# Second attention of a two-layer block: queries and keys projected into (channel x slice) partitions

## What was changed

The projection uses a weight matrix per group of eight slices (one dilation's queries, keys or values), with 96 rows and 128 columns in the order channel x slice, and zeros where a slice takes its input from another pair of half images. A group is one or two accumulated matmuls of 512 columns for each of two halves of the tokens, and its result stands in 128 partitions (channel x slice) with 4 groups x 256 pixels in each. Queries and keys are used from the SBUF buffers they are copied into. Values are stored to `vd` from their buffer and loaded with the halo as before. The 0/1 matrix that adds over channels now has four versions, one for each group. The expanded weights are loaded behind the last results of the first mixture of experts, into the arena. The order on VectorE becomes products(2), then products(1) among the softmax of 2, values(2), products(0) among the softmax of 1, values(1), the rest. The term buffers now lie in the value staging, the weights and one free group. The tokens are transposed 96 rows at a time instead of 48.

```diff
+        GROUP = GRP * PIX
+        q_at, k_at, v_at = ([(3 * t + i) * GROUP for i in range(len(DIL))] for t in range(3))
+        q1, k1 = [pixels(at) for at in q_at], [pixels(at) for at in k_at]
+        stage = [[ar(at[i], [2, BT]) for i in range(len(DIL))] for at in (q_at, k_at, v_at)]
-        prod = ar(SPU * PERB, [NN, CHQ, PIX])
-        term = [ar(SPU * PERB - (k + 1) * HD * QPIX, [HD, QPIX]) for k in range(TERMS)]
+        prod = ar(12 * GROUP, [NN, GRP, PIX])
+        wqkv1 = ar(9 * GROUP, [QKV_PARTS, P], KC)
+        term = [ar(at, [HD, QPIX]) for at in [11 * GROUP] + v_at[::-1] + [9 * GROUP, 10 * GROUP]]
+        ORDER = [(2, 0), (2, 1), (2, 2), (1, 0), (1, 1), (1, 2), (0, 0), (0, 1), (0, 2)]
+        def store_v(eng, i):
+            eng.wait_ge(s_("qkv_act"), act_copies((i, 2)))
+            eng.dma_start(vd[i].rearrange("c b g x -> (c b) (g x)"), ar(v_at[i], [GROUP])).then_inc(s_(f"v_out{i}"), 16)
         def load_v(eng, i):
+            src = vd[i].rearrange("c b g x -> (b g) c x")
+            eng.wait_ge(s_(f"v_out{i}"), 16)
...
         def attn1_sync(sp):
-            for b in (7, 6):
-                store_main(sp, b, 0)
...
             sp.wait_ge(s_("edges_clear"), len(edges))
+            for i in LAST_FIRST:
+                store_v(sp, i)
                 load_v(sp, i)
...
         def next_term():
                 if m >= TERMS:
                     v.wait_ge(s_("pv_sum"), m - TERMS + 1)
+                elif m > len(DIL):
+                    v.wait_ge(s_("qkv_mm"), len(ORDER))
+                elif m:
+                    v.wait_ge(s_(f"v_out{len(DIL) - m}"), 16)
...
-            for step in range(QKV_STEPS):
+            for t in range(2):
+                v.wait_ge(s_("qkv_mm"), t + 1)
+                to, of = bank_of((2, t), 1)
                 vec.tensor_copy(to, of).then_inc(s_("qkv_vec"), 1)
             for col in range(3):
                 products(2, col)
-            scores(2)
-            weights(2)
-            values(2)
-            for col in range(3):
-                products(1, col)
-            products(0, 0)
-            scores(1)
-            products(0, 1)
-            weights(1)
-            products(0, 2)
-            values(1)
+            for i in (1, 0):
+                products(i, 0)
+                scores(i + 1)
+                products(i, 1)
+                weights(i + 1)
+                products(i, 2)
+                values(i + 1)
             scores(0)
...
+            def qkv_group(group):
+                i, t = group
+                n = 3 * i + t
+                parts = image_pairs(n)
+                for half in range(2):
+                    for k, pair in enumerate(parts):
+                        image, side = divmod(pair, 2)
+                        src = xnT_v[:, side, half * 2 * BT:(half + 1) * 2 * BT].rearrange("p (g i x) -> p g i x", g=2, i=2)
+                        last = mm(ps[:, bank + half, :].rearrange("p (g x) -> p g x", g=2), wqkv1[:, QKV_FIRST[n] + k, :],
+                                  src[:, :, image, :], start=k == 0, stop=k == len(parts) - 1)
                 last.then_inc(s_("qkv_mm"), 1)
...
+            for group in ORDER[:4]:
+                qkv_group(group)
+            pe.wait_ge(s_("qkv_act"), act_copies((2, 1)))
+            pe.wait_ge(s_("qkv_vec"), 2)
+            qkv_group((1, 1))
             channel_sums(2)
+            pe.wait_ge(s_("qkv_act"), act_copies((2, 2)))
+            qkv_group((1, 2))
+            pe.wait_ge(s_("qkv_act"), act_copies((1, 0)))
+            qkv_group((0, 0))
+            pe.wait_ge(s_("qkv_act"), act_copies((1, 1)))
+            qkv_group((0, 1))
+            pe.wait_ge(s_("qkv_act"), act_copies((1, 2)))
+            channel_sums(1)
+            pe.wait_ge(s_("qkv_act"), act_copies((0, 0)))
+            qkv_group((0, 2))
+            pe.wait_ge(s_("qkv_act"), act_copies((0, 2)))
             neighbour_sums(2)
-            channel_sums(1)
             channel_sums(0)
...
+            for group in ORDER[:5]:
+                copy_group(group)
             copy_scores(2)
+            copy_group((1, 2))
+            copy_group((0, 0))
             exponentials(2)
+            copy_group((0, 1))
+            copy_scores(1)
+            copy_group((0, 2))
+            exponentials(1)
             value_sums(2)
-            copy_scores(1)
-            exponentials(1)
             copy_scores(0)
```

More of the change, by code:

```diff
@@ L71, with image_pairs @@
 SPU = 8
-ROW1 = 64
-ROWS1 = ROW1 + GCH
+def image_pairs(group):
+    return sorted({n // 18 for n in range(group * SPU, (group + 1) * SPU)})
+QKV_FIRST = [sum(len(image_pairs(g)) for g in range(group)) for group in range(3 * len(DIL) + 1)]
+QKV_PARTS = QKV_FIRST[-1]
 E, F, FT = 8, 768, 768 // P
@@ L332, in ln_transpose @@
                 for j in range(TPB):
[L333 to L337, removed]
+                    last = nc.tensor.transpose(ps[0:KC, b % 2 * 2 + k, j * P:(j + 1) * P],
+                                               xn[:, b % 2, j, k * KC:(k + 1) * KC], ident)
             last.then_inc(s_("xn_free"), 1)
@@ L1759, in wait_staged @@
[L1759 to L1775, removed]
@@ new lines, in build, with act_copies, bank_of @@
+        QKV_BANKS = {(2, 0): 4, (2, 1): 6, (2, 2): 0, (1, 0): 2, (1, 1): 4, (1, 2): 0, (0, 0): 2, (0, 1): 4, (0, 2): 2}
+        def act_copies(group):
+            return sum(1 if i == 2 and t < 2 else 2 for i, t in ORDER[:ORDER.index(group) + 1])
+        def bank_of(group, half):
+            return stage[group[1]][group[0]][:, half], ps[:, QKV_BANKS[group] + half, :]
+        def store_v(eng, i):
+            eng.wait_ge(s_("qkv_act"), act_copies((i, 2)))
+            eng.dma_start(vd[i].rearrange("c b g x -> (c b) (g x)"), ar(v_at[i], [GROUP])).then_inc(s_(f"v_out{i}"), 16)
@@ L2320, in layout @@
     wd = i["L1_conv_qkv_w"].T.reshape(GCH, 3 * GCH // HD, HD)
-    o["wqkv1"] = np.zeros((ROWS1, 3 * GCH), f)
-    for j in range(2):
-        for lo, hi in ((0, 3), (3, 9)):
-            o["wqkv1"][j * ROW1:j * ROW1 + GCH, lo * HD:hi * HD] = wd[:, lo:hi].transpose(0, 2, 1).reshape(GCH, -1)
+    o["wqkv1"] = np.zeros((2, GCH, QKV_PARTS, HD, SPU), f)
+    for group in range(3 * len(DIL)):
+        for k, pair in enumerate(image_pairs(group)):
+            for b in range(SPU):
+                n, ob = divmod(group * SPU + b, 9)
+                if n // 2 == pair:
+                    o["wqkv1"][n % 2, :, QKV_FIRST[group] + k, :, b] = wd[:, ob]
+    o["wqkv1"] = o["wqkv1"].reshape(KC, QKV_PARTS, P)
     o["wg0"], o["bg0"] = halves(i["L0_ffn_Wg"]), rows(i["L0_ffn_bg"])
@@ L2378, in halfwords @@
         return np.ascontiguousarray(bits.astype(np.uint16)).view(f)
+    fold = np.zeros((HD, SPU, GRP, SPU, GRP), f)
+    for b in range(SPU):
+        for g in range(GRP):
+            fold[:, b, g, b, g] = 1
     tok16 = np.tile(token + 1, (1, 2))
```

140 lines of the change are left out of this document (32 added, 108 removed).

## The computation

```python
def _forward(x, qkv_w, proj_w, proj_b):          # x: [4, 16, 16, 192], after layer norm
    hd = gd // nd                                # gd = 48, nd = 3, hd = 16
    xg = transpose(x, (0, 3, 1, 2)).reshape(G, B, gd, H, W)
    for g in range(G):
        qkv = einsum('oi,bihw->bohw', qkv_w, xg[g])
        qkv = qkv.reshape(nd, 3, B, gd // 3, H, W)
        for i in range(nd):
            outs.append(_dilate_attention(qkv[i, 0], qkv[i, 1], qkv[i, 2], hd, scale, KSZ, DILATIONS[i]))
    y = stack(outs).reshape(B, H, W, C)
    return y @ proj_w.T + proj_b

def _dilate_attention(q, k, v, head_dim, scale, ksz, dil):
    # q [B, 1 head, 16, L], k and v unfolded to [B, 1, 16, 9 neighbours, L]
    attn = softmax(einsum('bncl,bnckl->bnlk', qr, kp) * scale)
    return einsum('bnlk,bnckl->bnlc', attn, vp)
```

## Where the time went without the edit

| | before |
|---|---|
| median of 3 runs | 815.46 us (808.57 to 816.8) |
| profiled execution | 817.36 us, its span 815.5 us |
| busy over the span | PE 752.2 us (92%), PEld 623.5, DVE 410.0 (50%), ACT 302.7, POOL 374.0 |
| mean granted TensorE clock | 0.958 of full speed |
| DMA | 96.05 MB in 54189 packets, of which 17711 under 512 B |

### Its profile

One profiled execution on the slowest core, in us unless ns is written; L12 is line 12 of the kernel. 1 busy time (PEld: TensorE's weight loads), 2 busy tenths in 40 slices (PEclk: granted clock), 3 DMA queues, 4 the chain that ended last, 5 costly groups with the idle time before them and its releaser, 6 DMA issues.

```text
span 815.5 us, 20059 instructions
## 1 busy us (share of the span) xinstructions
PE 752.2 (92%) x6432; PEld 623.5 (76%) x6433; DVE 410.0 (50%) x982; ACT 302.7 (37%) x876; POOL 374.0 (46%) x764
## 2 busy tenths in 40 slices
PE   7989999999998999999999744969989999999997
PEld 4768888888864999999995522534756999999994
DVE  5345465557647534343424537998276443333413
ACT  2424454555543443342422630101261542424330
POOL 8655443430032677777741140000044777777730
PEclk9796999999999999999999986989999999999999
DMA  8595565565295211111114069400883111111106
GB/s 244 153 224 146 120 153 134 135 155 110 84 363 194 57 53 45 51 48 52 52 38 150 7 199 240 100 12 26 310 320 136 57 45 55 47 56 48 45 17 232
DMA packets 54189, 96.05 MB, mean 118 GB/s; under 512 B 17711, under 2 KB 36884, under 8 KB 54136
## 3 DMA queue, kind: packets, MB, share of 16 engines
q1 hardware_dynamic: 36040, 61.07, 25.3%
q0 software_dynamic: 17520, 33.74, 14.3%
q10 hardware_dynamic: 576, 0.52, 0.2%
HBM read 65.02 MB, written 31.52 MB: 118 GB/s over the span
## 4 chain that ended last, share of the span: by engine, by line
PE 75%; DMA 8%; DVE 8%; POOL 3%; ACT 2%; issue 2%; SPq 1%; DVEq 0%; POOLq 0%; ACTq 0%
PE ps L1539 19%; PE ps L1506 13%; PE ps L1531 7%; PE ps L2053 5%; PE ps L789 4%; PE ps L819 3%; DMA qq<-qkvd 2%; PE ps L839 2%; PE ps L863 2%; PE ps L765 2%; DMA arena<-yd 2%; PE ps L1500 1%; PE ps L905 1%; PE ps L798 1%; PE ps L2083 1%
## 5 line engine op out<-in xcount | busy, mean ns | idle before, releaser
L1593 ACT ACTIVATE arena<-ps,b1s 128x128 f32<-128x128 f32 x468 | 123.9, 419 | 229.0 <-PE ps L1531 228.9
L1539 PE MATMUL ps<-arena 128*128 x936 | 158.6, 328 | 1.2 <-ACT arena L1593 1.2
L1539 PEld LDWEIGHTS ps<-arena 128*128 128x128 f32 x936 | 151.4, 190 | 3.6 <-issue 1.6
L1506 PE MATMUL ps<-xnT 128*128 128x128 f32 x936 | 110.2, 275 | 0.2
L1506 PEld LDWEIGHTS ps<-xnT 128*128 128x128 f32 x936 | 108.7, 192 | 1.2 <-DVE xnT L1390 1.0
L282 POOL TENSOR_TENSOR rstd<-veps,cst 128x4 f32<-128x4 f32 (+1 forms) x12 | 14.9, 1239 | 178.7 <-DVE veps L276 178.6
L636 DVE TENSOR_REDUCE rt<-ps 98x2 f32<-98x392 f32 x96 | 53.0, 563 | 67.0 <-PE ps L819 67.0
L1620 POOL TENSOR_TENSOR credit<-credit 1x1 f32<-1x1 f32 x288 | 63.2, 220 | 36.6 <-PE ps L1501 14.5
L1640 POOL DMA_INDIRECT xnT<-xnd,gcur x72 | 71.8, 997 | 13.2 <-issue 10.0
L1402 DVE COPY xnT<-arena 128x768 f32 x78 | 44.3, 568 | 60.7 <-PE ps L1506 55.5
L1078 ACT ACTIVATE arena<-ps 98x392 f32<-98x392 f32 x96 | 46.7, 499 | 64.3 <-PE ps L839 63.8
(11 more groups left out here) (234 smaller groups left out, 1289.5 us busy)
## 6 DMA issues: line engine op xcount, KB each, us to landing
arena<-in_w SPq DMA_DIRECT2D x16, 576.0 KB, 11.3
arena<-in_w1a SPq DMA_DIRECT2D x16, 384.0 KB, 6.6
arena<-yd SPq DMA_DIRECT2D x8, 768.0 KB, 7.1
kk<-kd SPq DMA_DIRECT2D x48, 96.0 KB
qq<-qd SPq DMA_DIRECT2D x16, 264.0 KB
qq<-qd SPq DMA_DIRECT2D x16, 192.0 KB
arena<-in_w1b SPq DMA_DIRECT2D x16, 192.0 KB, 6.9
qd<-arena POOLq DMA_DIRECT2D x12, 224.0 KB, 5.4
```

Of the source, the lines that this page charges most:

```text
L1506: last = mm(hidden(r, f), wcura[r][:, f * P:(f + 1) * P], xgT[r][:, 0, :], start=f < 2, stop=False, skip_group_check=True)
L1539: last = mm(product(r), hidT[r][:, f, :], w2s[:, e, f, :], start=f == 0, stop=f == FT - 1)
L1593: last = nc.scalar.activation(hidT[r][:, f, :], hidden(r, f), ACT.Gelu, bias=b1s[l][:, bass.ds(e * FT + f, 1)])
```

## Expected

VectorE was taken to set the end around the change, waiting for queries and keys to go through memory. Terms of -18, -4 and +6 us made -16 from 815.5, so 799 us, range 791 to 807.

## On the chip

Run time went down by 1.5%.

| | before | changed |
|---|---|---|
| median | 815.91 us (808.57 to 816.8) | 802.61 us (801.27 to 806.11) |
| ratio | | 0.9847, 95% interval 0.9815 to 0.9878 |
| profiled execution | 817.36 us, span 815.5 us | 801.27 us, span 799.5 us |
| mean granted TensorE clock | 0.958 | 0.972 |
| DMA | 96.05 MB, 54189 packets | 90.30 MB, 49419 packets |

The changed kernel is faster by 13.3 us between the medians. Timed once more, in other rounds, it took 798.69 us against 814.57 (ratio 0.9756, 0.9699 to 0.9813). Two of those six executions, at 805.5 us, are counted as slow: the ratio leaves them out, and the median of the other four is 795.4 us. The two intervals of this one kernel do not meet, so medians of different rounds that lie within 1% of each other do not tell two kernels apart.

What follows compares the result with a forecast made beforehand.

Steps and rivals of the forecast that it cites:

- The first product comes 18 us earlier: On VectorE before the second attention: with queries and keys off the memory path, its first product starts at 471.3, not 489.09.
- the projection: On TensorE: 24 matmuls of 512 columns at 0.44 us each; six, 2.6 us from 468, stand ahead of the first product.
- The values' trip through memory: Values land near 487, before the first value product near 492; 1.31 us value wait and some 3 us softmax waits go.
- The fourth of the six buffers for value products: Staging of the last value group, stored by 502, while VectorE wants it at 495.5; charged 6 us.
- The sum: Whole kernel: -18 - 4 + 6 = -16 us, plus 0 to 1 for a larger constant load.
- The way to the other side: ScalarE's copies, term buffers and weight load chain with memory; two more 9 us round trips exposed, 817 us; slower given 0.04.

## Review

### Why the prediction was right

The prediction was 799 us (791 to 807) from 815.5, and the kernel took 802.6 us against 815.9, in later rounds 798.7 against 814.6. **The main cause is that queries and keys no longer go through memory.** In the kernel before, VectorE ended its projection copies and then idled 9.36 us for their loads. With those loads left out of the kernel before, and the input tokens read in their place, its first product of queries and keys came 9.5 us sooner, and the stretch from the first mixture of experts to the end of the second attention shrank from 131.82 to 121.29 us. The whole change shrank it to 117.14 us, in a second trace to 118.41. Below, numbers of the changed kernel are those of the first trace.

Point by point:

- **"The first product comes 18 us earlier."** Right in kind, too large: it came 14.1 us earlier (40.02 us from the start of the stretch and not 54.11). Of these, 9.5 us are the loads; the other 4.6 us are what is left for the projection, of which only two groups and not twelve steps with their copies stand ahead (no run shows that part alone). The mis-sized term is the projection. The prediction took 10.46 us for 24 filler matmuls from a row that counts 24 instructions, but the source has 12 there; a float32 matmul of 512 columns is two instructions of 0.44 us. The six matmuls ahead of the first product therefore needed 5.2 us and not 2.6 at full clock. That is 2.6 us, and the low clock of the next point another 1.9. Against them stands that the projection's first instructions did not wait for the last layer-norm copy (they began at 464.07 us, the copy ended at 465.64), where the prediction had let all of it start at 468, behind that copy: counted from the start of the stretch, 1.1 us sooner. With 0.3 us in gaps around the copy that is 3.7 us, the difference between the prediction's 471.3 and the measured start; its 17.8 us had been rounded to 18. In all the projection is 24 matmuls, so 48 instructions, and kept TensorE busy for 23.3 us, not 10.5; most of that runs beside VectorE's products and costs nothing.
- **TensorE's clock** was not in the prediction. Fewer and cheaper transposes left TensorE idle longer, and its granted clock fell from 1.00 to 0.50 ahead of the projection, whose first groups then took 7.1 us in place of 5.2. With a filler matmul between the transposes the clock stayed at 1.00 and the first product came at 37.28 us, 1.6 to 2.7 us sooner than in four traces without it. The Trainium skill, "TensorE: Matmul & The Clock Gate", Part 1, says that the default state is throttled and activity releases the throttle; by that rule, which the trace bears out here (1.00 before, with 32 instructions a block of transposes, 0.50 with 8, 1.00 with 16), work removed from TensorE can slow what follows.
- **"The values' trip through memory is hidden by the new order, and the 1.3 us wait for values and some 3 us of softmax waits go."** Right: 4.1 us went where the prediction had 4, namely 2.0 and 0.75 for the first dilation's softmax and 1.31 for values. Another 1.84 us that it did not name went too, VectorE's waits for TensorE's neighbour sums (0.81, 0.69 and 0.34), which in the kernel before ran at a granted clock of 0.60 (505 to 515 us) and in the changed kernel at 1.00. With VectorE's old order put back into the changed kernel the softmax waits returned (2.44 and 2.99 us), those for values and sums did not, and the stretch was 2.7 us longer than in the changed kernel's first trace and 1.4 longer than in its second; the medians do not show the difference. So the order is worth 1 to 3 us, and only with queries and keys on chip: alone in the kernel before, it made it 6 us slower (822.27 against 816.14 us), because VectorE then stood 10.04 us for the second dilation's loads.
- **"The fourth of the six buffers for value products is wanted at 495.5 and free at 502: 6 us."** The size is right, in part by luck: it waited 5.61 us, and 7.25 us in a second trace of the same kernel. The parts were other than said. From the start of that group's projection to the end of its copies the prediction allowed 2 us, and it took 4.8, for the same miscount of instructions; the store took 2.65 us and not 5. The two errors nearly cancel. With that group projected earlier the wait went and the stretch was 6.0 us shorter, of which 1.2 are a first product that came sooner by chance.
- **The sum.** Measured on VectorE: -14.1 for the first product, -5.9 for waits that went, +5.6 for the one that came, which is -14.4; the stretch shows -14.7, in the second trace -13.4. The prediction's -18, -4 and +6 made -16. Two errors of size stood against each other: 3.9 us too much for the first product, 1.9 too little for waits.
- **The way to the other side,** round trips of the values through memory, with VectorE waiting for one after another, did not happen: the only wait for memory behind the first product is that for the term buffer.

Between the medians it was 13.3 us the first time and 15.9 the second (19 without the two longest executions). The rest is spread ahead of that stretch: the filler matmuls behind the first mixture of experts began anywhere from 426.8 us (granted clock 1.00 from 60 to 80 us) to 437.2 us (0.72 there), in kernels that are the same up to there but for small loads.

### What to carry to other kernels

Where an engine waits for data that another engine made and a layout change sent through memory, look for a matrix with zeros that makes the layout in the matmul itself: here 24 large matmuls and a matrix of mostly zeros replaced 64 small ones and a round trip worth 9.5 us. When buffers are then shared to make room, follow the last writer of each: a value group that nobody needs yet held a buffer for value products for 5.6 us, and a change of order alone won back 4.8 us. Count matmuls of the source against instructions in the row before you price one. When TensorE gets less to do ahead of critical matmuls, read its granted clock there. And take two traces of a kernel before you say what an edit did to a wait: the same kernel waited 5.61 us in one execution and 7.25 in another, so beside the first alone a filler that was worth 1.7 us seemed to be worth 0.4 (on top of the earlier values it gave 1.2 us).

### What the runs showed of the hardware

- A float32 matmul of 512 columns is two instructions of 0.44 us at the full clock, 0.87 us in all. The Trainium skill, "FP8 and Floating Point Precision", TensorE Precision Notes, gives true FP32 four passes through the array. The trace agrees with an estimate from its clock: 512 columns at one a cycle of 2.4 GHz would be 0.213 us, and 0.87 is 4.1 times that.
- Transposes of this kernel keep the clock up as matmuls do. With each layer-norm transpose issued twice (16 instructions, 1.95 us a block) the granted clock was 1.00 up to the projection; as 16 plain matmul instructions (1.99 us) likewise; with 8 transposes (1.08 us) it fell to 0.50. The Trainium skill, "TensorE: Matmul & The Clock Gate", Part 4, says that transposes in transpose mode do not count as activity in the same way; for these float32 transposes the runs show no difference, and the measurement decides.
- Work taken away at a low clock can give nothing back. With two of the first six projection matmuls left out (one execution), the clock rose later, and 24 instructions took 14.10 us where 28 had taken 13.12 to 14.16.
- The clock can differ between two executions of one kernel at the same place. Behind 3.11 us in which TensorE was idle, the same 40 instructions took 5.2 us in one trace of the changed kernel, at a granted clock of 1.00, and 6.9 us in the other.
- A store of 512 KB from 128 partitions, 4 KB in each, landed in 2.65 us; one of 384 KB from 96 partitions took 4.0 us in the kernel before, where other stores ran beside it.
